# Two-layer graph network with a mixer and experts: when VectorE and TensorE read a turn's window positions and counts

## Chip, cores, metric

The kernel runs on one core of a Trainium2 chip. The metric is the device time of one execution in microseconds (us), the median of the runs.

## What is computed

The input is a graph of 12500 nodes with 256 features and 212500 edges sorted by destination. The rows are normalised, two graph layers gather a row for each edge, weigh it and sum by destination, a linear-attention mixer runs on the normalised rows, and a layer of eight experts closes. Cut to what the change touches:

```python
def _gcn_layer(x, W, b, edge_weight, edge_src, edge_dst):
    support = x @ W
    msgs = support[edge_src] * edge_weight[:, None]
    agg = jax.ops.segment_sum(msgs, edge_dst, num_segments=N_NODES)
    return agg + b
h = jax.nn.elu(_gcn_layer(x, W1, b1, edge_weight, src, dst))
h = jax.nn.elu(_gcn_layer(h, W2, b2, edge_weight, src, dst))
...
xn = _layernorm(x, axis=-1)
x = x + gnn(xn) + mix(xn)
x = x + ffn(_layernorm(x, axis=-1))
```

## The kernel before

`program` (at the end of the file) runs four parts one after the other: `gather` for layer one, `gather` for layer two, `route` and `experts`. The change is in `gather`, which serves both layers.

A layer's edges are cut into 104 **turns** of 2048 edges (16 slots of 128). The text numbers the turns of a layer from 0, t = 2i + u, where u is the half of the double buffers. A turn goes through these engines:

- **GpSimd** (`fetch`, L593) issues 16 indirect DMAs, one a slot, each of which brings 128 rows of `xn` (layer one) or `h` (layer two) into `rows[:, u]`. Before it starts a turn it waits for `idx_loaded[u]` (SyncE's load of the indices) and for `rows_used[u]`.
- **VectorE** (`take`, L625 to L632) copies the turn's relative destinations and weights and makes `sel` (`selection`, L530 to L534): 16 `tensor_scalar` operations on 128x64, one a slot, that hold the weight of an edge in the column of its destination and zero elsewhere. `take(t + 1)` is called in turn t, one turn ahead.
- **TensorE** (`window_products`, L519 to L528) multiplies rows and `sel`, four groups of four slots a turn, into the PSUM tile `sums`. Its first product of turn t raises `rows_used` of the other half (L795 hands it over), which lets GpSimd start the fetch of turn t + 1. Group g waits for `rows_loaded[u][g]`; the first group also waits for `turn_added` of the turn before, since `sums` has no second buffer.
- **VectorE** adds each group's sums into `agg` at the window's start `low[g]` (`add_window`, L536 to L538), once TensorE has raised `summed` for the turn, and then raises `turn_added` (L702).

Beside the gather the engines carry other work in each turn, written into the order by hand: `mix` (keys and values in layer one, the attention of one 128-row tile a turn in layer two) and `dense` (the linear part, eight turns behind the gather; in layer two also a layernorm and the gate's logits). In layer one the first 14 turns are **early**: the rows come from the unnormalised `x`, and VectorE (`row_statistics`, `row_finish`, `tile_statistics`, `tile_finish`, L302 to L338) and ScalarE (`normalise`, L356 to L362) normalise them in place before TensorE uses them, and normalise `x` into `xn` beside that. In an early turn t, VectorE's order is: finish of the turn's last row groups, `take(t + 1)`, `tile_statistics`, the two loads, the adds, and then the statistics of the first groups of turn t + 1. In a later turn it is: `take(t + 1)`, `mix` and `dense`, the two loads, the adds. Early turns are written out in full; most others are in a loop with two turns a pass.

Of the kernel before, what the change touches and what calls it, by code (L numbers as in the profile page):

```python
# [89 lines left out]
def load_values(nc, engine, of, most):  # L90

    return nc.values_load_multi_w_load_instructions(of, engines=(engine,), min_val=0, max_val=most)[1]  # L92
# [369 lines left out]
def gather(nc, m, layer, source, mixer, denser, opens=False):  # L462
# [4 lines left out]
    with ExitStack() as ctx:  # L467
# [47 lines left out]
        def is_early(i, u):  # L515

            return opens and isinstance(i, int) and 2 * i + u < EARLY
# [9 lines left out]
                        last.then_inc(before, 1)  # L527
            return last  # L528

        def selection(u):  # L530
            for k in range(SLOTS):
                last = nc.vector.tensor_scalar(sel[:, u, k, :], m.cols[:, :], rel_now[:, u, k:k + 1],  # L532
                                               wgt_now[:, u, k:k + 1], ALU.is_equal, ALU.mult)
            return last  # L534
# [5 lines left out]
        with nc.Block(f"gather{layer}") as block:  # L540
# [81 lines left out]

            @block.vector
            def _(dve):
                def take(t, u):  # L625

                    nc.vector.tensor_copy(rel_now[:, u, :], m.dst_rel[:, bass.ds(t * SLOTS, SLOTS)]
                                          ).then_inc(rel_ready, 1)
                    nc.vector.tensor_copy(wgt_now[:, u, :], m.wgt[:, bass.ds(t * SLOTS, SLOTS)]
                                          ).then_inc(rel_ready, 1)  # L630
                    dve.wait_ge(rel_ready, 2 * t + 2)
                    selection(u).then_inc(sel_ready, 1)  # L632

                if opens:
                    start.dve_spans(dve)
                    start.tile_statistics(dve, 0)
                    start.tile_statistics(dve, 1)
                    start.tile_finish(dve, 0)
                    start.tile_finish(dve, 1)
                    start.dve_tables(dve)  # L640
                take(0, 0)
                mix.dve_begin(dve)
                if opens:
                    start.row_statistics(dve, 0, 0)
                    start.row_statistics(dve, 0, 1)
                    start.row_finish(dve, 0, 0)
                    start.tile_statistics(dve, 2)
                    start.row_finish(dve, 0, 1)
                    start.row_statistics(dve, 0, 2)
                    start.tile_finish(dve, 2)  # L650
                else:
                    nc.vector.memset(m.agg[:, 0, :], 0.0).then_inc(agg_zeroed, 1)
                dense.dve_begin(dve)
                wait_apart(dve, agg_zeroed, 2, m.passed)

                def turn(i, u):
                    t = 2 * i + u
                    is_open = is_early(i, u)
                    dense.dve(dve, i, u, 0)
                    mix.dve(dve, i, u, 0)  # L660
                    if is_open:
                        start.row_finish(dve, t, 2)
                        mix.dve(dve, i, u, 1)
                        start.row_statistics(dve, t, 3)
                        mix.dve(dve, i, u, 2)
                        start.row_finish(dve, t, 3)
                        dense.dve(dve, i, u, 2)
                    if not before_first(i, u, 1):
                        dve.wait_ge(summed, t)
                        dve.sem_inc(m.passed, 1)  # L670
                    take(t + 1, 1 - u)
                    if is_open:
                        start.tile_statistics(dve, ln_units_of(t)[0])
                    else:
                        mix.dve(dve, i, u, 1)
                        dense.dve(dve, i, u, 1)
                        mix.dve(dve, i, u, 2)
                        dense.dve(dve, i, u, 2)
                    low = load_values(nc, mybir.EngineType.DVE, m.table[0:1, bass.ds(t, 1), 0:TURN], N - 1)  # L679
                    first, end = load_values(nc, mybir.EngineType.DVE, m.table[0:1, bass.ds(t, 1), TURN:TURN + 2], NP)  # L680
                    wait_apart(dve, summed, t + 1, m.passed)
                    for g in range(TURN):
                        if g or not before_first(i, u, 1):
                            dve.wait_ge(added, t * TURN + g)
                        add_window(g, low[g]).then_inc(added, 1)
                    wait_apart(dve, added, t * TURN + TURN, m.passed)
                    with dve.If(first < end):
                        with dve.Fori(first, end) as w:

                            nc.vector.tensor_scalar(rel_now[:, u, :], rel_now[:, u, :], float(-WIN), None,  # L690
                                                    ALU.add).then_inc(further_step, 1)
                            dve.wait_ge(further_step, further_steps * w + 1)
                            selection(u).then_inc(further_sel, 1)
                            dve.wait_ge(further_sum, w + 1)
                            for g in range(TURN):
                                at = low[g] + (w - first + 1) * WIN

                                inside = at <= SPARE
                                at = dve.snap(inside * at + (1 - inside) * SPARE).with_bounds(min_val=0, max_val=SPARE)
                                add_window(g, at).then_inc(further_step, 1)  # L700
                                wait_apart(dve, further_step, further_steps * w + g + 2, m.passed)
                    dve.sem_inc(turn_added, 1)  # L702
                    mix.dve(dve, i, u, 3)
                    if is_open:
                        before, between = ln_units_of(t)
                        start.tile_finish(dve, before)
                        start.row_statistics(dve, t + 1, 0)
                        start.row_statistics(dve, t + 1, 1)
                        start.row_finish(dve, t + 1, 0)
                        start.tile_statistics(dve, between)  # L710
                        start.row_finish(dve, t + 1, 1)
                        start.row_statistics(dve, t + 1, 2)
                        start.tile_finish(dve, between)
                    if opens and isinstance(i, int) and t == TURNS - 4:
                        start.dve_scales(dve)

                two_by_two(dve, loops, turn, peeled)
                mix.dve_end(dve)
                dense.dve_end(dve)
                if opens:  # L720
                    start.dve_end(dve)
# [52 lines left out]
            def _(pe):  # L774
# [7 lines left out]

                def turn(i, u):
                    t = 2 * i + u
                    first, end = load_values(nc, mybir.EngineType.PE, m.table[0:1, bass.ds(t, 1), TURN:TURN + 2], NP)  # L785
                    mix.pe(pe, i, u, 0)
                    if not before_first(i, u, 1):
                        wait_apart(pe, turn_added, t, m.pe_passed)
                    wait_apart(pe, sel_ready, t + 1, m.pe_passed)
                    for g in range(TURN):  # L790
                        if is_early(i, u):
                            pe.wait_ge(start.unit_normed, start.number["rows", t, g] + 1)
                        elif g % SUB == 0:
                            pe.wait_ge(rows_loaded[u][g // SUB], 16 * GROUP * SUB * (i + 1))
                        past = rows_used[1 - u] if g == 0 and not before_first(i, u, 1) else None  # L795
                        last = window_products(g, u, past)
                        if g < TURN - 1:
                            mix.pe(pe, i, u, 1 + g)
                        if g == TURN - 2:
                            dense.pe(pe, i, u)  # L800
                    last.then_inc(summed, 1)
                    with pe.If(first < end):
                        with pe.Fori(first, end) as w:
                            pe.wait_ge(further_sel, w + 1)
                            for g in range(TURN):
                                last = window_products(g, u, None)
                            last.then_inc(further_sum, 1)
                    mix.pe(pe, i, u, TURN)
# [1445 lines left out]
```

## Time and profile before

| | |
|---|---|
| median of 3 runs | 5081.67 us (5080.75 to 5083.9) |
| the profiled execution | 5074.46 us |
| its span, first to last instruction | 5072.8 us |
| granted TensorE clock, mean | 0.835 |
| TensorE busy / VectorE busy / GpSimd busy | 81% / 53% / 69% |

The profile's times are from the span's start. Layer one's turns begin with the span and end at about 2241 us, where GpSimd issues layer two's first DMA; layer two's last adds are at 4363 us; routing and experts fill the rest. The granted clock is TensorE's: 1.0 is 2.4 GHz, 0.5 is 1.2 GHz. An engine's "idle before" a group of instructions is put down to a releaser; "issue" means that it waited for nothing that the profile shows as a wait, for instance for its own sequencer.

### The profile page before, as it was taken

Reading aid. Unit: us, or ns where it says so; the run is one execution under the profiler, and the core shown is the slowest. Engines: PE = TensorE matmul, PEld = TensorE weight load, DVE = VectorE, ACT = ScalarE, POOL = GpSimd, SP = SyncE. Lnnn points to the kernel's source line nnn. Section 1 sums busy time; section 2 is a strip of 40 time slices with the busy share of each in tenths; the row PEclk is TensorE's granted clock in tenths of the full one; section 3 lists DMA queues with packets and bytes.
Section 4 is the critical chain, followed back from the end, with each engine's and each line's share of the span. In section 5 each row is a group of like instructions: output and inputs, shape, how many; then the busy total and the mean of one; then the engine's idle time right before and its main releaser. Section 6 shows DMA issues by size and latency. Waiting matters only on the chain. (4 is left out here: it accounts for less than half of the span.)

```text
span 5072.8 us, 87798 instructions
## 1 busy us (share of the span) xinstructions
PE 4119.9 (81%) x24996; PEld 3740.8 (74%) x24997; DVE 2663.8 (53%) x9762; ACT 1049.0 (21%) x3047; POOL 3478.7 (69%) x3763
## 2 busy tenths in 40 slices
PE   3547777778777777769889888899889998689998
PEld 3446777667766767668888888888888887468887
DVE  5654333333333333345677666666666665554444
ACT  6552101001000100011222222222222221241111
POOL 4546777777777777767777777777777777235554
PEclk7667767777777776659999999999999998699999
DMA  5543444444444444434555555555545555322222
GB/s 180 165 132 113 118 119 118 117 119 118 117 118 118 117 118 118 133 99 121 144 148 149 152 151 148 147 145 150 151 144 147 146 149 151 98 73 73 73 73 69
DMA packets 353609, 639.48 MB, mean 126 GB/s; under 512 B 104669, under 2 KB 229470, under 8 KB 353374
## 3 DMA queue, kind: packets, MB, share of 16 engines
q0 software_dynamic: 171648, 468.94, 32.7%
q1 hardware_dynamic: 178086, 155.32, 9.6%
q10 hardware_dynamic: 3744, 13.63, 0.7%
q8 instruction: 63, 1.03, 0.1%
q14 instruction: 68, 0.56, 0.0%
HBM read 548.72 MB, written 88.87 MB: 126 GB/s over the span
## 5 line engine op out<-in xcount | busy, mean ns | idle before, releaser
L524 PEld LDWEIGHTS sums<-sel,rows 128*128 128x128 f32 x13312 | 1918.5, 226 | 855.1 <-DMA rows<-xn,idx 323.2
L524 PE MATMUL sums<-sel,rows 128*128 128x64 f32 x13312 | 1939.9, 310 | 731.7 <-DVEq L702 295.9
L593 POOL DMA_INDIRECT rows<-h,idx x1632 | 1558.2, 955 | 514.1 <-issue 496.7
L593 POOL DMA_INDIRECT rows<-xn,idx x1440 | 1366.8, 949 | 448.2 <-issue 438.3
L532 DVE TENSOR_SCALAR sel<-cols,rel_now,wgt_now 128x64 f32<-128x64 f32 x3360 | 778.7, 339 | 7.8
L538 DVE TENSOR_TENSOR agg<-agg,sums 128x128 f32 x832 | 240.5, 289 | 784.4 <-issue 457.6
L851 DVE TENSOR_TENSOR pre<-z,b_g 128x256 f32<-128x256 f32 x98 | 41.6, 425 | 515.1 <-PE z L846 515.1
L593 POOL DMA_INDIRECT rows<-in_x,idx x192 | 181.9, 947 | 175.4 <-issue 175.4
L2057 PE MATMUL e_hidden_ps<-tokens_t,w 128*128 128x256 f32 x1248 | 278.0, 381 | 0.9 <-ACT tokens_t L2081 0.9
L2069 PE MATMUL y_ps<-w,e_hidden 128*128 128x256 f32 x1248 | 277.1, 380 | 0.0
L1228 PE MATMUL hidden_ps<-xt,w 128*128 128x128 f32 x1568 | 250.3, 283 | 18.5 <-ACT msg_t L1349 18.0
L2057 PEld LDWEIGHTS e_hidden_ps<-tokens_t,w 128*128 128x128 f32 x1248 | 238.6, 191 | 34.1 <-ACT tokens_t L2081 1.3
L2069 PEld LDWEIGHTS y_ps<-w,e_hidden 128*128 128x128 f32 x1248 | 235.1, 191 | 30.6
L1228 PE MATMUL hidden_ps<-msg_t,w 128*128 128x128 f32 x1568 | 239.9, 276 | 0.0
L1228 PEld LDWEIGHTS hidden_ps<-xt,w 128*128 128x128 f32 x1568 | 208.7, 194 | 35.7 <-ACT msg_t L1349 35.7
L1188 PE MATMUL row_ps<-w,hidden 128*128 128x256 f32 x784 | 213.7, 422 | 0.0
L1228 PEld LDWEIGHTS hidden_ps<-msg_t,w 128*128 128x128 f32 x1568 | 207.6, 193 | 0.0
L1029 PE MATMUL kv_proj<-w_k,kv_xt 128*128 128x256 f32 x392 | 198.0, 661 | 0.0
L1255 ACT ACTIVATE ln_var<-var 128x1 f32<-128x1 f32 x196 | 39.8, 203 | 719.0 <-DVE var L1237 719.0
L1047 DVE TENSOR_SCALAR k_min<-kv_proj 128x256 f32<-128x256 f32 x98 | 41.6, 425 | 263.0 <-PE kv_proj L1029 263.0
L1188 PEld LDWEIGHTS row_ps<-w,hidden 128*128 128x128 f32 x784 | 162.7, 218 | 22.6
L1215 PE MATMUL row_ps<-w_m,msg_t 128*128 128x256 f32 x392 | 116.1, 420 | 65.6 <-ACT msg_t L1340 65.5
(228 smaller groups left out, 5157.7 us busy)
## 6 DMA issues: line engine op xcount, KB each, us to landing
rows<-h,idx POOLq DMA_INDIRECT x1632
rows<-xn,idx POOLq DMA_INDIRECT x1440
w<-in_ffn_w SPq DMA_DIRECT2D x16, 1024.0 KB, 7.8
ln_tiles<-in_x SPq DMA_DIRECT2D x26, 512.0 KB, 3.7
xn<-ln_tiles ACTq DMA_DIRECT2D x26, 512.0 KB, 3.1
kv_tile<-xn SPq DMA_DIRECT2D x98, 128.0 KB
h<-h_rows SPq DMA_DIRECT2D x98, 128.0 KB, 2.0
tile<-xn SPq DMA_DIRECT2D x98, 128.0 KB
```

What stands on the lines that cost most here:

```text
L524: last = nc.tensor.matmul(sums[:, g, h, :], rows[:, u, k, h * P:(h + 1) * P], sel[:, u, k, :], start=(c == 0), stop=(c == GROUP - 1))
L532: last = nc.vector.tensor_scalar(sel[:, u, k, :], m.cols[:, :], rel_now[:, u, k:k + 1], wgt_now[:, u, k:k + 1], ALU.is_equal, ALU.mult)
L538: return nc.vector.tensor_tensor(window, window, sums[:, g, :, :], ALU.add)
L593: nc.gpsimd.indirect_dma_start(out=rows[:, u, k, :], out_offset=None, in_=source, in_offset=bass.IndirectOffsetOnAxis(ap=of[:, u, k:k + 1] ...
L851: nc.vector.tensor_tensor(pre[:, :], z, b_g1[:, :], ALU.add).then_inc(pre_ready, 1)
L1029: last = nc.tensor.matmul(proj[n][:, 0, :], xt[:, k, :], w[:, k, :], start=(k == 0), stop=(k == KD - 1))
L1047: nc.vector.tensor_scalar(k_min[:, :], proj[0][:, 0, :], 0.0, None, ALU.min).then_inc(k_min_ready, 1)
L1188: last = nc.tensor.matmul(row_ps[1], hidden[:, o, :], m.w_2[:, o, :], start=(o == 0), stop=(o == F1 // P - 1))
L1215: last = nc.tensor.matmul(row_ps[0], msg_t[:, k, :], m.w_m[:, k, :], start=(k == 0), stop=(k == KD - 1))
L1228: last = nc.tensor.matmul(hidden_ps[:, o, :], m.w_1[:, k, o * P:(o + 1) * P], of, start=(k == 0), stop=(k == 2 * KD - 1))
L2057: last = nc.tensor.matmul(hidden_ps[f % HB], m.w1[u][:, k, f * P:(f + 1) * P], tokens_t[:, k, :], start=(k == 0), stop=(k == KD - 1))
L2069: last = nc.tensor.matmul(y_ps[tt], hidden[:, f, tt * P:(tt + 1) * P], m.w2[u][:, f, :], start=(f == 0), stop=(f == FC - 1))
```

## The change

`take` gets the two loads as functions. VectorE now makes slots 0 to 7 of the selection, reads `low`, makes slots 8 to 15, and reads `first` and `end`; the loads ahead of the adds go. TensorE reads its two counts behind the products of its first group. The first call, `take(0, 0)`, is ahead of the turns and stays as it was. Nothing that is computed changes.

```diff
-        def selection(u):
-            for k in range(SLOTS):
+        def selection(u, first=0, end=SLOTS):
+            for k in range(first, end):
...
-                def take(t, u):
+                def take(t, u, loads=None):
...
                     dve.wait_ge(rel_ready, 2 * t + 2)
-                    selection(u).then_inc(sel_ready, 1)
+                    if loads is None:
+                        selection(u).then_inc(sel_ready, 1)
+                        return None
+                    selection(u, 0, SLOTS // 2)
+                    low = loads[0]()
+                    selection(u, SLOTS // 2, SLOTS).then_inc(sel_ready, 1)
+                    return low, loads[1]()
...
+                    def load_low():
+                        return load_values(nc, mybir.EngineType.DVE, m.table[0:1, bass.ds(t, 1), 0:TURN], N - 1)
+
+                    def load_further():
+                        return load_values(nc, mybir.EngineType.DVE, m.table[0:1, bass.ds(t, 1), TURN:TURN + 2], NP)
...
-                    take(t + 1, 1 - u)
+                    low, (first, end) = take(t + 1, 1 - u, (load_low, load_further))
                     if is_open:
                         start.tile_statistics(dve, ln_units_of(t)[0])
                     else:
...
-                    low = load_values(nc, mybir.EngineType.DVE, m.table[0:1, bass.ds(t, 1), 0:TURN], N - 1)
-                    first, end = load_values(nc, mybir.EngineType.DVE, m.table[0:1, bass.ds(t, 1), TURN:TURN + 2], NP)
                     wait_apart(dve, summed, t + 1, m.passed)
...
                 def turn(i, u):
                     t = 2 * i + u
-                    first, end = load_values(nc, mybir.EngineType.PE, m.table[0:1, bass.ds(t, 1), TURN:TURN + 2], NP)
                     mix.pe(pe, i, u, 0)
...
                         last = window_products(g, u, past)
+                        if g == 0:
+                            first, end = load_values(nc, mybir.EngineType.PE,
+                                                     m.table[0:1, bass.ds(t, 1), TURN:TURN + 2], NP)
```

VectorE, an early turn of layer one, from the selection for the next turn to the first add, before:

```order
L532 TENSOR_SCALAR sel<-cols,rel_now,wgt_now 128x64 x16
L308 BN_STATS unit_stats<-ln_tiles 128x6 x4
L312 BN_AGGR unit_mv<-unit_stats 128x2 x4
L92 TENSOR_LOAD table
L92 ISA x8
L92 TENSOR_LOAD table
L92 ISA x4
L538 ISA
L538 TENSOR_TENSOR agg<-agg,sums 128x2x64
```

and with the change (the file is 13 lines longer behind the edit):

```order
L532 TENSOR_SCALAR sel<-cols,rel_now,wgt_now 128x64 x8
L92 TENSOR_LOAD table
L92 ISA x8
L532 TENSOR_SCALAR sel<-cols,rel_now,wgt_now 128x64 x8
L92 TENSOR_LOAD table
L92 ISA x4
L308 BN_STATS unit_stats<-ln_tiles 128x6 x4
L312 BN_AGGR unit_mv<-unit_stats 128x2 x4
L538 ISA
L538 TENSOR_TENSOR agg<-agg,sums 128x2x64
```

The first load (`low`) and its eight instructions now divide the selection, the second stands ahead of the statistics (`unit_stats`), and nothing of them is left ahead of the add.

VectorE, a turn of layer two's loop with the change, from the selection to the attention's message (`den`, `inv`, `msg`), which TensorE waits for:

```order
L532 TENSOR_SCALAR sel<-cols,rel_now,wgt_now 128x64 x8
L92 ISA
L92 TENSOR_LOAD table
L92 ISA x8
L532 TENSOR_SCALAR sel<-cols,rel_now,wgt_now 128x64 x8
L92 ISA
L92 TENSOR_LOAD table
L92 ISA x4
L1291 TENSOR_SCALAR den<-num_ps 128x8
L1294 RECIPROCAL inv<-den 128x8
L1296 TENSOR_TENSOR msg<-num_ps,inv 128x256
```

Before, the 16 operations of the selection stood together and `den` came right behind them; the two loads stood behind the turn's last operation, `logits`, and ahead of the first add, some 50 instructions later.

TensorE, layer two's loop, from the last products of a turn (`hidden_ps`) to the next turn's second group, before:

```order
L1228 MATMUL hidden_ps<-msg_t,w 128x128 x2
L92 ISA
L92 TENSOR_LOAD table
L92 ISA x4
L524 MATMUL sums<-sel,rows 128x64 x8
L1202 MATMUL num_ps<-kv,q_min 128x132 x2
L1188 MATMUL row_ps_2<-w,hidden 128x256 x4
L524 MATMUL sums<-sel,rows 128x64 x8
```

and with the change:

```order
L1241 MATMUL hidden_ps<-msg_t,w 128x128 x2
L524 MATMUL sums<-sel,rows 128x64 x8
L92 ISA
L92 TENSOR_LOAD table
L92 ISA x4
L1215 MATMUL num_ps<-kv,q_min 128x132 x2
L1201 MATMUL row_ps_2<-w,hidden 128x256 x4
L524 MATMUL sums<-sel,rows 128x64 x8
```

The load of the counts moved from ahead of the first group's eight products to behind them, ahead of `num_ps`.

## Rows read from the trace of the kernel before

**Rows 1.** Stretches: length, busy us of PE, PEld, DVE, ACT, POOL, granted clock, DMA.
```profile
60.00:412.00 352.00, 172.03 (x971) 157.39 (x969) 210.52 (x973) 196.96 (x497) 182.27 (x193) 0.65 0.44 142
412.00:2217.00 1805.00, 1400.63 (x7349) 1270.92 (x7349) 641.68 (x2451) 176.89 (x533) 1366.43 (x1440) 0.71 0.42 119
...
2430.00:2610.00 180.00, 161.95 (x1234) 150.03 (x1234) 125.38 (x471) 41.95 (x143) 136.42 (x144) 0.99 0.51 148
...
3264.00:4250.00 986.00, 884.30 (x6538) 826.59 (x6537) 677.06 (x2557) 222.77 (x769) 734.84 (x770) 0.96 0.51 148
```
**Rows 2.** GpSimd's DMA issues in 60-412, 431-2217, 3264-4250: busy, mean ns, idle before.
```profile
L593 POOL DMA_INDIRECT rows<-in_x,idx x192 | 181.9, 947 | 175.4 <-issue 175.4
...
L593 POOL DMA_INDIRECT rows<-xn,idx x1425 | 1352.6, 949 | 434.1 <-issue 434.1
...
L593 POOL DMA_INDIRECT rows<-h,idx x770 | 735.7, 955 | 251.5 <-issue 242.0 <-DMA idx<-in_src 6.4 <-PE sums L524 3.0
```
**Rows 3.** Order of time, turns 5 and 6 of layer one: start, length, instruction, idle before.
```profile
180.46 3.68 PE L524 MATMUL sums<-sel,rows 128*128 128x64 f32 x16 [11.60 <-ACT rows L360]
...
181.95 0.94 POOL L593 DMA_INDIRECT rows<-in_x,idx  x1 [6.86 <-issue]
...
190.85 3.68 DVE L532 TENSOR_SCALAR sel<-cols,rel_now,wgt_now 128x64 f32<-128x64 f32 x16
...
195.89 0.38 DVE L312 BATCH_NORM_AGGREGATE unit_mv<-unit_stats 128x2 f32<-128x6 f32 x4
...
199.37 1.55 DVE L538 TENSOR_TENSOR agg<-agg,sums 128x128 f32 x4 [3.10 <-issue]
...
207.95 1.97 PE L524 MATMUL sums<-sel,rows 128*128 128x64 f32 x8 [12.58 <-ACT rows L360]
```
**Rows 4.** Who waited, 60-411: engine, line, releaser, total us, times, longest.
```profile
DVE agg L538 <- issue: 36.8, 13, 3.5
```
**Rows 5.** VectorE in order of time, turn 13 of layer one.
```profile
422.63 3.74 DVE L532 TENSOR_SCALAR sel<-cols,rel_now,wgt_now 128x64 f32<-128x64 f32 x16
427.38 1.55 DVE L538 TENSOR_TENSOR agg<-agg,sums 128x128 f32 x4 [1.01 <-issue]
```
**Rows 6.** VectorE's loads in 422-427.2 and 167-175: ns min/median/max, first to last start.
```profile
L92 DVEq SEQ_ASSERT  x6: 23/23/33, 425.1 to 427.1; - x6
...
L92 DVEq TENSOR_LOAD <-table x2: 529/754/980, 423.9 to 426.0; - x2
...
L92 DVEq TENSOR_LOAD <-table x2: 354/446/537, 169.0 to 170.5; - x2
```
**Rows 7.** VectorE's adds in turn 37 of layer two, in order of time.
```profile
3018.25 1.56 DVE L538 TENSOR_TENSOR agg<-agg,sums 128x128 f32 x4 [3.56 <-issue]
```
**Rows 8.** Who waited, 3264-4250 (turns 50 to 97 of layer two).
```profile
DVE agg L538 <- issue: 165.7, 49, 3.9
```
**Rows 9.** Who waited, 2430-2610 (turns 9 to 17 of layer two).
```profile
PEld sums L524 <- DMA rows<-h,idx: 11.1, 9, 2.0
```
**Rows 10.** TensorE's groups in order of time: turns 14, 15, 18 and 50 of layer two.
```profile
2536.06 1.89 PE L524 MATMUL sums<-sel,rows 128*128 128x64 f32 x16
...
2551.54 1.97 PE L524 MATMUL sums<-sel,rows 128*128 128x64 f32 x16 [0.34 <-DVEq L702]
...
2555.58 1.89 PE L524 MATMUL sums<-sel,rows 128*128 128x64 f32 x16
...
2612.71 2.07 PE L524 MATMUL sums<-sel,rows 128*128 128x64 f32 x16 [1.22 <-DVEq L702]
...
2618.45 1.89 PE L524 MATMUL sums<-sel,rows 128*128 128x64 f32 x16
...
3266.41 1.99 PE L524 MATMUL sums<-sel,rows 128*128 128x64 f32 x16 [1.93 <-DVEq L702]
```
**Rows 11.** TensorE's load of the counts ahead of turn 38 of layer two.
```profile
L92 PEldq SEQ_ASSERT  x2: 18/18/18, 3018.2 to 3018.5; - x2
L92 PEldq TENSOR_LOAD <-table x1: 541/541/541, 3017.4 to 3017.4; - x1
```

## Prediction

> **What bounds the kernel now.** I read the stretches first, then GpSimd's issues, then the order of time in one turn of each kind, then the waits. A stretch with no busy engine at the top is bound by the pace of something, and GpSimd shows it. Between 431 and 2217 us its 1425 issues take 1352.6 us and the idle time between them 434.1 us, 0.305 us each with no longer wait [rows 2]: (1352.6 + 434.1) / 1425 = 1.254 us an issue, 16 a turn, 20.06 us a turn. So layer one from turn 15 on runs at GpSimd's pace; TensorE and VectorE are ahead of it, and no instruction that they save there counts. Two stretches leave that pace.
>
> The first is turns 0 to 13 of layer one. GpSimd's 192 issues in 60-412 us have 175.4 us of idle time [rows 2], 192 x 0.305 = 58.5 of it the usual spacing and the rest waits of 7 to 30 us at the turns' starts: its fetch of turn 6 starts at 181.95 after 6.86 us idle, 1.49 us behind TensorE's first product of turn 5 at 180.46 [rows 3], which frees the buffer. TensorE in turn came out of 11.60 us idle there, and 12.58 at turn 6, both times for rows that ScalarE had to normalise. These rows wait for VectorE: selection 190.85 to 194.53, statistics to 196.27, 3.10 us of nothing, adds 199.37 to 200.92, and only behind the adds the statistics of the next turn's first rows, so TensorE begins turn 6 at 207.95, 27.5 us after turn 5 [rows 3]. VectorE's own order is a link of that chain, and the reads of the table stand in it: what VectorE waits for ahead of the adds is "issue", its sequencer, 36.8 us in 13 turns, 2.8 us each [rows 4].
>
> The second is turns 50 to 97 of layer two. There 770 issues have 251.5 us of idle time [rows 2]; at 0.305 each it would be 234.5, so GpSimd waited 17.0 us. TensorE's first group of turn 50 starts at 3266.41, that of turn 18 at 2612.71 [rows 10]: 32 turns in 653.7 us, 20.43 us each, 0.37 more than GpSimd's 20.06. So TensorE and VectorE fall behind from turn 18 on, use up the buffer's lead by turn 50, and then GpSimd waits for them. VectorE has no slack in this loop: behind its last operation its sequencer works for 3.56 us before the adds of turn 37 [rows 7], 165.7 us in 49 turns, 3.38 each [rows 8], and TensorE's next first group waits for the adds' `turn_added` (1.93 us idle at turn 50) [rows 10].
>
> **Part one: the reads ahead of the adds go.** In turns 0 to 12 of layer one this frees the 36.8 us of [rows 4]. Turn 13 has no statistics behind its selection, and shows what the new order will look like: the selection runs from 422.63 to 426.37 and its adds start at 427.38, 1.01 us idle [rows 5], with the first read started at 423.9 and the second at 426.0 [rows 6]. So the sequencer handed over all 16 operations within 423.9 - 422.63 = 1.27 us, 0.08 us each, and did its reads while the engine worked through its queue.
>
> **Part two: the reads inside the selection cost something there.** Eight operations are handed over in 0.63 us; then comes the first read with its four values, 423.9 to 426.0 = 2.1 us where the load takes 0.98, 169.0 to 170.5 = 1.5 us where it takes 0.35 [rows 6] (the two alternate from turn to turn); operation 9 can start 2.77 or 2.15 us after the first. The engine finishes its first eight in 8 x 3.68 / 16 = 1.84 us [rows 3], so it idles 0.93 or 0.31 us. The second read, 426.0 to 427.1 = 1.1 us [rows 6], is covered by the other eight (1.84 less 0.63 for handing over = 1.2 us). In the 13 turns 6 x 0.93 + 7 x 0.31 = 7.8 us. Ahead of the adds there stay some semaphore and address steps: the adds of turn 13 start 0.28 us behind the last of the reads' steps [rows 5, 6]; I take 0.2 x 13 = 2.6 us.
>
> Sum for the early turns: 36.8 - 7.8 - 2.6 = 26.4 us. Nothing takes the place of it: the adds also need TensorE's last group, and the 1.8 us of statistics still lie between the selection and them; the fetch of a turn needs its 20 us of a 27-us turn, which becomes 25; the first rows needed are GpSimd's earliest. Bounds: all of 36.8 if the selection does not grow, and 0 if the engine empties for each read.
>
> From turn 15 of layer one to its end the saving is carried along unchanged by GpSimd's pace; the longer selection there lies beside GpSimd's issues.
>
> **Part three: layer two.** VectorE's loop becomes 20.43 - 3.38 + 0.6 (mean of 0.93 and 0.31) + 0.2 = 17.9 us. But `msg` stands right behind the selection, and TensorE's turn waits for it, so TensorE's own turn is next: from second group to second group 2555.58 - 2536.06 = 19.52 us [rows 10], with 11.1 / 9 = 1.2 us a turn of wait for rows in that stretch [rows 9], so 18.3 us, and 18.9 if the whole 0.6 is added at `msg`. Both are under 20.06. GpSimd then sets the pace in turns 50 to 97 too, as it does in turns 9 to 17, and the 17.0 us go. Bounds: 0, if the loop stays at 20.4, and 17.0; I take 17.0, as both loops clear 20.06 by over 1 us.
>
> What could stand against that is TensorE's clock, since it now waits for rows in each turn. In turns 9 to 17, where it did so nine times [rows 9], it was granted 0.99, against 0.96 in turns 50 to 97 [rows 1]; in layer one it waits more and has 0.71 [rows 1]. I follow the nearest stretch, turns 9 to 17, which has the same work and the same pace.
>
> The Trainium skill, "TensorE: Matmul & The Clock Gate", section "HAM oscillation — how this bites in real kernels", says of a kernel whose matmuls wait for a DMA at each tile that every tile then starts at the throttled clock. By that rule the sum would be that of the third rival below and not mine; turns 9 to 17 speak against it here, layer one for it.
>
> **Part four: TensorE's counts.** Ahead of turn 38 of layer two the read ran from 3017.4 to 3018.5, 1.1 us [rows 11], beside the last products of the turn, so taking it away there saves nothing. Behind the first group it lies beside that group's 1.97 us [rows 10]; early in layer one the group takes 3.68 us [rows 3]. Zero; if its cover were gone, 1.1 us a turn on TensorE alone, which in layer two would make 18.9 into 20.0, still not over GpSimd's pace.
>
> **Sum.** 26.4 + 17.0 = 43.4 us. The profiled execution took 5074.46 us, the median of the runs shown is 5081.67, 7.2 above; the same saving from the median gives **5038.3 us**.
>
> **Rivals.**
> (1) *Only the early turns gain.* TensorE's turn, with `msg` later and the read behind the first group, may stay near 20.4 in layer two; it has no more than 1.1 us to give. Against it: the 3.4 us that VectorE gives back. Time: 5081.67 - 26.4 = 5055.3.
> (2) *The change doesn't do what it says.* If a read amid the selection holds the engine for as long as it held the adds, the selection grows by the 2.8 us that the adds gain, and both loops stay as long as they were. For it: in each other turn the first read alone takes 2.1 us. Against it: turn 13, where the engine ran through ten operations meanwhile [rows 5, 6]. Time: about 5081, within 0.2%.
> (3) *Slower by TensorE's clock.* Between the first and second group turn 18 took 2618.45 - 2612.71 = 5.74 us, turn 15 took 2555.58 - 2551.54 = 4.04 [rows 10]: a fall to the lower clock there costs 1.7 us. With one such fall in every turn behind the wait for rows, TensorE's turn is 18.9 + 1.7 = 20.6; with the counts' read uncovered as well 21.7. It decides from 20.06 on: over turns 9 to 97 that is 89 x 0.54 = 48 us to 89 x 1.64 = 146 us against my forecast, so 5086 to 5184. For it: layer one's 0.71. Against it: turns 9 to 17, and that a slower TensorE waits less.
> (4) *More than forecast.* The selection does not grow and the adds follow at once: 36.8 + 17.0, 5027.9.
>
> **How the numbers follow.** Forecast, with its errors of some 8 us either way: 0.66. Rival 1, or a part of layer two's gain: 0.17. Rival 2: 0.09. Rival 3: 0.04. Rival 4 and below: 0.04. The likeliest case gives 5038.3. The range goes from rival 4's 5028 up to 5060, which takes in rival 1; it leaves out the other two and the edges, under 2 in 10. A measurement of this kernel can tell 0.2%, some 10 us, from no change: faster 0.66 + 0.17 + 0.04 = 0.87, same 0.09, slower 0.04.
>
> **What would show it.** Right: VectorE's idle time ahead of the adds in 60-400 us falls from 36.8 to about 3 us; the selection of those turns takes 4.0 or 4.6 us, with the gap between operations 8 and 9; GpSimd's first gapless turn starts some 26 us earlier; its idle time in layer two is 0.305 an issue throughout, and TensorE waits for rows in nearly every turn there. Wrong: selections of 6 us (rival 2); GpSimd still waiting at turns' starts in layer two (rival 1); a granted clock well under 0.96 between 2500 and 4200 us with TensorE's turns over 20.06 (rival 3).

## The result and the profile after

| | before | after |
|---|---|---|
| median of 4 runs each, us | 5081.73 (5080.75 to 5083.9) | 5021.93 (5020.7 to 5026.25) |
| the profiled execution, us | 5074.46 | 5022.62 |
| its span, us | 5072.8 | 5020.9 |

The ratio is 0.9883, 95% interval 0.9866 to 0.99, and the medians are 59.8 us apart, where 43.4 were forecast; 5021.93 us lies below the lower end of the forecast's range, 5028.0. Between the two profiled executions it is 51.8 us; the profiled execution of before was 7.3 us faster than its median, that of after 0.7 us slower. GpSimd's issues cut both spans into pieces:

| piece of the span | before, us | after, us | difference |
|---|---|---|---|
| start to GpSimd's first issue of turn 15 | 431.65 | 396.00 | -35.65 |
| from there to layer one's last issue | 1785.12 | 1782.96 | -2.16 |
| to layer two's first issue | 24.46 | 24.51 | +0.05 |
| layer two's issues | 2112.08 | 2097.85 | -14.23 |
| behind them | 719.47 | 719.62 | +0.15 |

So the gain lies in the two places of the forecast, early turns and layer two. In the early turns the forecast, 26.4 us, was 9 us too small.

**Early turns.** Below are GpSimd's issues of after in 56-376, 396-2181 and 3228-4200 us, one answer each (busy time, mean ns of one issue, then the idle time before them).

```profile
L593 POOL DMA_INDIRECT rows<-in_x,idx x192 | 181.6, 946 | 142.4 <-issue 142.4
```
```profile
L593 POOL DMA_INDIRECT rows<-xn,idx x1424 | 1349.5, 948 | 433.7 <-issue 433.7
```
```profile
L593 POOL DMA_INDIRECT rows<-h,idx x771 | 738.3, 958 | 234.9 <-issue 229.7 <-DMA idx<-in_src 5.2
```

The same 192 early issues have 142.4 us of idle time where they had 175.4 [rows 2], 33.0 less. TensorE's first groups of turns 5 and 6, in order of time, show it turn by turn:

```profile
168.22 3.68 PE L524 MATMUL sums<-sel,rows 128*128 128x64 f32 x16 [9.06 <-ACT rows L360]
...
192.53 3.68 PE L524 MATMUL sums<-sel,rows 128*128 128x64 f32 x16 [9.34 <-ACT rows L360]
```

They are 24.3 us apart, against 27.5 [rows 3]; from turn 0 to turn 13 it is 25.2 a turn on average, before 28.0: 2.8 less, as much as the stall of the reads was [rows 4]. Among the waits of 56-376 us there is no longer one of an add for "issue"; what is left of the adds' waits is this:

```profile
DVE agg L538 <- DVE agg L538: 0.4, 2, 0.2
```

VectorE's read of `low` takes 0.35 us in one turn (the short load) and 0.97 us in the next (the long load). VectorE in order of time, in turn 4 of after (selection of turn 5, short load) and in turn 5 (selection of turn 6, long load):

```profile
154.29 3.70 DVE L532 TENSOR_SCALAR sel<-cols,rel_now,wgt_now 128x64 f32<-128x64 f32 x16
157.92 1.39 DVE L308 BATCH_NORM_STATS2 unit_stats<-ln_tiles 128x6 f32<-128x256 f32 x4
159.34 0.38 DVE L312 BATCH_NORM_AGGREGATE unit_mv<-unit_stats 128x2 f32<-128x6 f32 x4
159.64 1.52 DVE L538 TENSOR_TENSOR agg<-agg,sums 128x128 f32 x4
```
```profile
178.26 1.90 DVE L532 TENSOR_SCALAR sel<-cols,rel_now,wgt_now 128x64 f32<-128x64 f32 x8
180.46 1.87 DVE L532 TENSOR_SCALAR sel<-cols,rel_now,wgt_now 128x64 f32<-128x64 f32 x8 [0.30 <-issue]
182.25 1.40 DVE L308 BATCH_NORM_STATS2 unit_stats<-ln_tiles 128x6 f32<-128x256 f32 x4
183.68 0.38 DVE L312 BATCH_NORM_AGGREGATE unit_mv<-unit_stats 128x2 f32<-128x6 f32 x4
183.97 1.52 DVE L538 TENSOR_TENSOR agg<-agg,sums 128x128 f32 x4
```

With the short load the selection is as long as it was (3.70 us); with the long one there is a gap of 0.30 us ahead of operation 9. The adds follow the statistics at once, 1.64 us behind the selection, where 4.2 to 5.1 lay before. Forecast were gaps of 0.31 and 0.93 us, and 0.2 us ahead of the adds. Over turns 0 to 12 together, the adds came 38.0 us nearer to the ends of the selections (21.1 us behind them, 59.1 before), and the 13 selections grew by 3.0 us (51.0 us, 48.0 before): 35.0 us net, close to the piece's 35.65. VectorE's reads in 178-184 us tell why (durations in ns: least, median, most; first and last start):

```profile
L92 DVEq FUSED_REGOPS  x6: 183/183/190, 179.3 to 181.6; - x6
L92 DVEq SEQ_ASSERT  x6: 23/23/23, 179.6 to 181.8; - x6
L92 DVEq TENSOR_LOAD <-table x2: 526/758/989, 178.3 to 180.7; - x2
```

The first read starts at 178.306, 0.04 us behind the first of the eight operations and not 0.63: all eight stood in the engine's queue already. The second ends at 181.8, before the selection does.

**Layer two.** GpSimd's 771 issues in turns 50 to 97 have 234.9 us of idle time, 0.305 each: no wait is left, where 17.0 us were [rows 2]. TensorE and VectorE now wait for it and for each other; from the list of waits in 3228-4200 us:

```profile
DVE agg L538 <- PE sums L524: 95.8, 38, 4.5
PEld sums L524 <- DMA rows<-h,idx: 87.7, 62, 2.4
```

In 38 of the turns VectorE now comes to the adds ahead of TensorE's sums, where its own sequencer held the adds up for 3.38 us a turn [rows 8], and TensorE waits for the rows. The granted clock in the stretches that answer to [rows 1] (it is the last but two of the columns):

```profile
396.00:2181.00 1785.00, 1392.66 (x7271) 1262.43 (x7270) 633.63 (x2409) 169.18 (x513) 1349.55 (x1424) 0.70 0.41 119
2394.00:2574.00 180.00, 167.39 (x1236) 157.35 (x1235) 129.22 (x482) 43.55 (x143) 136.35 (x144) 0.94 0.52 148
3228.00:4200.00 972.00, 896.80 (x6529) 838.24 (x6528) 682.52 (x2545) 233.27 (x767) 737.36 (x771) 0.93 0.51 149
```

It fell from 0.99 to 0.94 in turns 9 to 17 and from 0.96 to 0.93 in turns 50 to 97, where the forecast went by 0.99; that was too little to bring TensorE's turn over GpSimd's 20.06 us.

### The profile page after: what moved, and what is told of

It is laid out like the page before. It is cut to its first block and busy times, and to the rows that moved or that the text cites. A ratio compares the mean times of both kernels' runs of the same rounds, so it can differ in the third digit from the quotient of the medians.

```text
span 5020.9 us, 87881 instructions
## 1 busy us (share of the span) xinstructions
PE 4163.2 (83%) x24996; PEld 3782.1 (75%) x24997; DVE 2681.1 (53%) x9762; ACT 1071.3 (21%) x3047; POOL 3478.5 (69%) x3763
## 5 line engine op out<-in xcount | busy, mean ns | idle before, releaser
L524 PE MATMUL sums<-sel,rows 128*128 128x64 f32 x13312 | 1977.3, 313 | 702.1 <-DMA rows<-xn,idx 287.3
L532 DVE TENSOR_SCALAR sel<-cols,rel_now,wgt_now 128x64 f32<-128x64 f32 x3360 | 792.5, 337 | 62.0 <-issue 53.8
L593 POOL DMA_INDIRECT rows<-in_x,idx x192 | 181.6, 946 | 142.4 <-issue 142.4
L1241 PE MATMUL hidden_ps<-xt,w 128*128 128x128 f32 x1568 | 266.5, 297 | 1.1 <-ACT msg_t L1362 0.9
L1241 PE MATMUL hidden_ps<-msg_t,w 128*128 128x128 f32 x1568 | 251.6, 286 | 0.0
L1241 PEld LDWEIGHTS hidden_ps<-xt,w 128*128 128x128 f32 x1568 | 231.3, 212 | 11.0 <-ACT msg_t L1362 11.0
L1241 PEld LDWEIGHTS hidden_ps<-msg_t,w 128*128 128x128 f32 x1568 | 220.7, 204 | 0.0
L1201 PE MATMUL row_ps<-w,hidden 128*128 128x256 f32 x784 | 185.3, 379 | 0.0
L879 ACT ACTIVATE exps<-pre 128x256 f32<-128x256 f32 x98 | 40.8, 416 | 634.8 <-DVE pre L864 634.8
L2099 ACT ACTIVATE e_hidden<-e_hidden_ps,b 128x256 f32<-128x256 f32 x156 | 73.8, 473 | 425.3 <-PE e_hidden_ps L2070 425.3
```

What stands on the lines that cost most here:

```text
L524: last = nc.tensor.matmul(sums[:, g, h, :], rows[:, u, k, h * P:(h + 1) * P], sel[:, u, k, :], start=(c == 0), stop=(c == GROUP - 1))
L593: nc.gpsimd.indirect_dma_start(out=rows[:, u, k, :], out_offset=None, in_=source, in_offset=bass.IndirectOffsetOnAxis(ap=of[:, u, k:k + 1] ...
L1201: last = nc.tensor.matmul(row_ps[1], hidden[:, o, :], m.w_2[:, o, :], start=(o == 0), stop=(o == F1 // P - 1))
L1241: last = nc.tensor.matmul(hidden_ps[:, o, :], m.w_1[:, k, o * P:(o + 1) * P], of, start=(k == 0), stop=(k == 2 * KD - 1))
L2099: nc.scalar.activation(hidden[:, f, :], hidden_ps[f % HB], ACT.Relu, bias=m.b1[u][:, f:f + 1]).then_inc(by_act, 1)
```

## The experiments

Two things were open: whether the early turns give some 35 us, the whole stall, or the 26 of the forecast; and where the 8.0 us come from by which the medians differ more than the profiled executions. The first four runs share their runs of the kernel before (median 5085.02), so do the next four (5078.35) and the last four (5083.9). Line numbers move by a few with each edit. Where a saving in us is given beside a ratio, it is the ratio times that median; the medians themselves can differ by 1 to 3 us more or less.

**before_again**: the kernel before, without an edit.

> The kernel before once more, for a second trace of it. Its profiled run of before took 5074.5 us and its other runs 5080.8 to 5083.9. Theory A: what differs from run to run is how long GpSimd waits at the turns' starts in layer two (17.0 us in the profiled run); a run of 5082 us shows about 24 us there. Theory B: the 7 us lie elsewhere, and GpSimd waits 17 us again.

Measured: 5083.06 us, ratio 0.9999 (0.999 to 1.0008); its profiled execution took 5083.98, 9.5 more than the first one. GpSimd's issues in layer two, 2430-3264 and 3264-4250 us:

```profile
L593 POOL DMA_INDIRECT rows<-h,idx x658 | 628.1, 955 | 206.4 <-issue 198.8 <-DMA idx<-in_src 4.6 <-PE sums L524 3.0
```
```profile
L593 POOL DMA_INDIRECT rows<-h,idx x770 | 737.2, 957 | 249.8 <-issue 240.7 <-DMA idx<-in_src 6.4 <-PE sums L524 2.7
```

Over the whole of layer two GpSimd waited 21.1 us here (what its gaps exceed 0.305 us by), 16.3 in the first profile; in the other kernels below that leave layer two as it was, 17.9 (`pe_only`), 20.3 (`early_turns`) and 24.0 (`layer_one_rest`). So the execution on which the forecast's 17.0 rests waited least of five, and a usual one has 20 us for the change to take. Of the 9.5 us these waits are 4.8; 5.3 are in layer one's steady turns, whose issues came a little slower (1790.4 us, not 1785.1); the rest of layer two and what follows it took 2.6 more, and the early turns 3.1 less (GpSimd begins turn 15 at 428.58 us, not 431.65). The theory that larger waits make up the whole difference is half right, and a single piece can differ by 3 to 7 us between two executions of the same kernel.

**early_turns**: VectorE's reads amid the selection in the early turns alone; TensorE as before. The divided `take` and the two functions are those of the change.

```diff
-                    take(t + 1, 1 - u)
+                    amid = is_open
+                    if amid:
+                        low, (first, end) = take(t + 1, 1 - u, (load_low, load_further))
+                    else:
+                        take(t + 1, 1 - u)
...
+                    if not amid:
+                        low = load_low()
+                        first, end = load_further()
```

> VectorE's reads are amid the selection in the 14 early turns of layer one alone; all others, and TensorE's, stay where they were. Theory A (the queue takes eight operations at once, so the first read begins with the first operation, and the adds follow at once): 35 us less than before, selections of 3.7 and 4.1 us. Theory B (the prediction's working): 26 us less, selections of 4.0 and 4.6 us. In both, GpSimd still waits 17 to 25 us at turns' starts in layer two.

Measured: 5045.7 us, ratio 0.9928 (0.9915 to 0.9942), 36.6 us (the medians differ by 39.3). GpSimd's early issues in 60-376 us:

```profile
L593 POOL DMA_INDIRECT rows<-in_x,idx x192 | 182.0, 948 | 138.8 <-issue 138.8
```

That is, as it happens, also 36.6 us less idle time than before [rows 2]. The early turns give their whole stall, not 26 us, which would be a ratio of 0.9949 and outside the interval.

**layer_two**: the same edit with `amid = not opens`, so in layer two alone.

> VectorE's reads are amid the selection in layer two alone. Theory A: GpSimd's waits in layer two go wholly, 17 to 24 us less than before by what before has in the same kind of run; the early turns of layer one as before, 36 to 37 us of idle time ahead of their adds. Theory C (layer two gains nothing by itself): 0.

Measured: 5064.92 us, ratio 0.9963 (0.9949 to 0.9976), 18.8 us (the medians differ by 20.1). In 3264-4250 us GpSimd has no wait left (783 x 0.305 = 238.8):

```profile
L593 POOL DMA_INDIRECT rows<-h,idx x783 | 748.1, 955 | 238.5 <-issue 229.1 <-DMA idx<-in_src 9.1 <-PE sums L524 0.3
```

With the 36.6 of the early turns that makes 55.4 us; the two parts add up to the gain within their intervals.

**pe_only**: TensorE's part alone; the load moves from the turn's start to behind `window_products` of the first group, as in the change.

```diff
-                    first, end = load_values(nc, mybir.EngineType.PE, m.table[0:1, bass.ds(t, 1), TURN:TURN + 2], NP)
...
+                        if g == 0:
+                            first, end = load_values(nc, mybir.EngineType.PE,
+                                                     m.table[0:1, bass.ds(t, 1), TURN:TURN + 2], NP)
```

> TensorE's read behind its first group alone; VectorE as before. Theory A: 0, within 5 us either way, as the read was beside the last products of the turn and is now beside the first group. Theory D (the read delays or speeds layer two's turns): 1.1 us a turn from turn 18 of layer two on, some 80 us either way.

Measured: 5082.22 us, ratio 0.9997 (0.9988 to 1.0006), an interval of some 4.5 us either way: no cost of TensorE's read shows in either place.

**after_again**: the changed kernel.

> The changed kernel once more, on the chip of the next three, as their measure: 0.985 to 0.990 of before in every theory. GpSimd has no waits at the turns' starts in layer two.

Measured: 5020.72 us, ratio 0.9885 (0.987 to 0.99); the yardstick for the next three.

**split10**, **split4**: the first read behind ten, or four, operations of the selection instead of eight; the edit, of split10, is against the changed kernel.

```diff
-                    selection(u, 0, SLOTS // 2)
+                    selection(u, 0, 10)
...
-                    selection(u, SLOTS // 2, SLOTS).then_inc(sel_ready, 1)
+                    selection(u, 10, SLOTS).then_inc(sel_ready, 1)
```

> The first read behind ten operations of the selection in place of eight. Theory A (the queue takes some ten operations at once): the first read still begins with the first operation, ten operations last 2.23 us and cover its 2.1, the selection is 3.7 us in all turns, and layer one's early turns save 2 to 3 us more than with eight. Theory B (each operation costs 0.08 us to hand over): the read begins 0.8 us after the first operation, the selection is 4.4 us in the turns with a long load and 3.7 in the others, and the time is that of the changed kernel or 1 us more.

Measured: 5023.53 us, ratio 0.9889 (0.9874 to 0.9904). VectorE in order of time, and its loads, in a turn with the long load:

```profile
177.60 3.73 DVE L532 TENSOR_SCALAR sel<-cols,rel_now,wgt_now 128x64 f32<-128x64 f32 x16
```
```profile
L92 DVEq TENSOR_LOAD <-table x2: 528/750/973, 177.6 to 180.0; - x2
```

The read starts 0.03 to 0.11 us behind the first operation, and in all early turns but one the gap is gone, as expected. The 2 to 3 us that this should save were not to be seen; the interval is wider than they are.

> The first read behind four operations. Theory A: the read begins 0.04 us after the first operation; four operations last 0.9 us and cover less than half of it; the selection takes 4.9 us in turns with a long load, 4.3 in the others; in 13 early turns that is 12 us more than the changed kernel; layer two stays at GpSimd's pace. Theory B: the read begins 0.3 us after the first operation, the selection takes 5.2 and 4.6 us, 16 us more than the changed kernel.

Measured: 5032.78 us, ratio 0.9908 (0.9893 to 0.9923), 12 us over `after_again`. The same turn:

```profile
181.04 0.98 DVE L532 TENSOR_SCALAR sel<-cols,rel_now,wgt_now 128x64 f32<-128x64 f32 x4
183.21 2.76 DVE L532 TENSOR_SCALAR sel<-cols,rel_now,wgt_now 128x64 f32<-128x64 f32 x12 [1.18 <-issue]
```

Four operations run out while the read goes on. Cover that is missing is paid in the early turns, as much of it as theory A had (12 us); in layer two, where the selections are longer as well (some 5.05 and 4.43 us), GpSimd still has next to no waits (1.5 us in all).

**reads_first**: both reads ahead of `take`, with nothing of the selection in the engine's queue; the edit is against the changed kernel, and TensorE's read stays behind its first group.

```diff
-                    low, (first, end) = take(t + 1, 1 - u, (load_low, load_further))
+                    low = load_low()
+                    first, end = load_further()
+                    take(t + 1, 1 - u)
```

> Both reads ahead of the copies and the selection, where VectorE's queue is empty; the way ahead of the adds is free as in the changed kernel. Theory A (the saving comes from the queued operations that cover the reads, not from the free way ahead of the adds): the selection starts 2.5 to 3.2 us later in each early turn and nothing is saved there; layer two's loop stays at 20.4 us: the time of before within 10 us, or longer, as the attention's message comes 3 us later. Theory E (what counts is that turn_added comes at once behind the products): most of the changed kernel's saving stays, 40 us or more.

Measured: 5363.38 us, ratio 1.0563 (1.0549 to 1.0578): 285 us slower than before. Theory E is refuted; theory A had allowed that it might be longer, for the late message, but named no such size. The early turns are as long as before: there the reads need the queued operations as cover. It is layer two, whose turns take 23.9 us. Its clock in 3000-3500 us, then VectorE and TensorE in order of time in one turn:

```profile
3000.00:3500.00 500.00, 460.10 (x2844) 428.94 (x2843) 299.32 (x1110) 99.70 (x336) 319.27 (x335) 0.78 0.44 127
```
```profile
3014.16 0.42 DVE L1479 TENSOR_TENSOR pre<-z_xf,b_g 128x256 f32<-128x256 f32 x1 [2.61 <-PE z_xf L1474]
...
3023.49 0.17 DVE L627 COPY rel_now<-dst_rel 128x16 f32 x1 [3.24 <-issue]
```
```profile
3004.18 0.44 PE L1224 MATMUL turn_ps<-ident,msg 128*128 128x128 f32 x2 [0.77 <-DVE msg L1298]
...
3005.76 2.07 PE L1230 MATMUL row_ps<-w_m,msg_t 128*128 128x256 f32 x4 [0.93 <-ACT msg_t L1355]
3007.63 3.52 PE L524 MATMUL sums<-sel,rows 128*128 128x64 f32 x16
```

VectorE stands 3.24 us for the reads, so the message comes later; TensorE waits 0.77 us for it (1.18 in other turns) and 0.93 for its transpose, and then runs at the lower of its levels: the third group takes 3.52 us, in after 1.89, and `row_ps` 2.07, in after 1.13. From the start of `row_ps` to the end of `z_xf` are 8.4 us, in after 4.4. That makes `z_xf` late, for which VectorE then waits 2.61 us more, each turn. In after TensorE waits 0.24 us ahead of `row_ps`, and not for the message. The granted clock is 0.78 against 0.96 before. That these waits are what lowers the clock is read from the order of the rows; it was not tried apart.

**split12**, **split16**: the first read behind twelve operations, and both reads behind all sixteen.

> The first read stands behind twelve operations of the selection instead of eight; nothing else differs from the changed kernel. Theory A (VectorE's sequencer hands about ten operations over at once and then one for each that the engine finishes, 0.23 us): the first read of an early turn starts 0.04 us behind the first operation with a cut at eight or ten, and about 2 x 0.23 = 0.4 us behind it with a cut at twelve; the selection stays at 3.7 us. Theory B (each operation takes 0.08 us to hand over, the step of my prediction): the read starts 12 x 0.08 = 0.95 us behind the first operation. The time: within 0.2% of the changed kernel, ratio 0.988 to 0.991.

Measured, in one execution alone and so without a ratio: 5025.37 us. In the early turns the read starts 0.03 to 0.18 us behind the first operation, and the selection takes 3.7 us:

```profile
174.00 3.69 DVE L532 TENSOR_SCALAR sel<-cols,rel_now,wgt_now 128x64 f32<-128x64 f32 x16
```
```profile
L92 DVEq TENSOR_LOAD <-table x2: 531/752/972, 174.2 to 176.4; - x2
```

> Both reads stand behind the whole selection, ahead of the statistics (early turns) or of the attention's message (layer two). Theory A: the first read starts about 6 x 0.23 = 1.3 us behind the first operation and has its steps done 2.8 (short load) to 3.4 us (long load) behind it, the second read 1.1 us later, 3.9 to 4.5; the engine's queue runs out at 3.7 us, so the selection takes 3.7 us and the operation behind it starts 0.2 to 0.9 us late. In 14 early turns that is 3 to 12 us, given back as 0 to 7 us, since the cut at ten showed that some of such a delay costs nothing: ratio 0.988 to 0.991. Layer two stays at GpSimd's pace with no waits, as the message comes under 1 us later than in the changed kernel. Theory B: the same start of the read, since both give 1.3 us there. What it would refute: a gain that needs the read in the midst of the selection at all.

Measured: 5030.95 us, ratio 0.9899 (0.9884 to 0.9914). In the early turns the read starts 1.01 to 1.24 us behind the first operation, 1.01 in half of them:

```profile
179.43 3.68 DVE L532 TENSOR_SCALAR sel<-cols,rel_now,wgt_now 128x64 f32<-128x64 f32 x16
183.84 1.40 DVE L308 BATCH_NORM_STATS2 unit_stats<-ln_tiles 128x6 f32<-128x256 f32 x4 [0.72 <-issue]
```
```profile
L92 DVEq TENSOR_LOAD <-table x2: 534/751/968, 180.4 to 182.6; - x2
```

Operations start 0.223 us apart, so five have started by 1.01 us and 16 - 5 = 11 still stand in the queue; in three of the early turns, and in turn 13 of the kernel before (1.27 us [rows 5, 6]), it is six, which leaves ten. With twelve, all are handed over when the first one starts: eleven stand behind it. So theory A holds, with ten to eleven places; theory B's 0.95 us for twelve does not. And nearly all of the gain stays when no read stands in the midst of the selection: what counts is that operations are queued ahead of the reads and other work than the adds behind them.

**layer_one_rest**: the edit of `early_turns` with `amid = opens and not is_open`.

> The reads go amid the selection only in layer one's turns from 14 on; early turns, layer two and TensorE's order are as before. My theory: GpSimd's issues set the pace there (20.06 us a turn), so nothing changes: ratio 0.998 to 1.002, layer one's turns 15 to 103 in 1783 to 1791 us. Rival (the adds are on the path there too): VectorE frees some 3 us a turn in 89 turns, so 100 us or more less.

Measured: 5081.25 us, ratio 0.9999 (0.999 to 1.0008). GpSimd sets the pace there, and the reads are off the path; its issues in 431-2215 us are the same as in [rows 2]:

```profile
L593 POOL DMA_INDIRECT rows<-xn,idx x1424 | 1350.5, 948 | 433.6 <-issue 433.6
```

**dve_only**: VectorE's part of the change alone; against the changed kernel, TensorE's read goes back to the turn's start.

```diff
+                    first, end = load_values(nc, mybir.EngineType.PE, m.table[0:1, bass.ds(t, 1), TURN:TURN + 2], NP)
                     mix.pe(pe, i, u, 0)
...
-                        if g == 0:
-                            first, end = load_values(nc, mybir.EngineType.PE,
-                                                     m.table[0:1, bass.ds(t, 1), TURN:TURN + 2], NP)
```

> VectorE's part of the change alone; TensorE reads its counts ahead of its first group, as before. My theory: all of the gain is VectorE's: ratio 0.987 to 0.991, GpSimd without waits in layer two. Rival (TensorE's read matters once VectorE no longer sets the loop's length): GpSimd waits in layer two again, at least 5 us of them, and the ratio is over 0.990.

Measured: 5025.32 us, ratio 0.9889 (0.9874 to 0.9904), with no waits of GpSimd in layer two. The whole gain, as far as the interval tells, is VectorE's. No version of these is measurably faster than the changed kernel.

## Why the prediction was wrong in size

The miss is 59.8 - 43.4 = 16.4 us. By the pieces above it is 9.3 in the early turns (35.65 for 26.4), 8.0 by which the medians differ more than the two profiled executions, 2.2 in layer one's steady turns, and -2.8 in layer two; -0.2 lies between and behind the layers.

The traces of the other runs hold the same pieces and give a steadier measure than one pair. GpSimd begins turn 15 at 430.9 us in the mean of the five kernels whose early turns are as before (428.6 to 432.3: `before`, `before_again`, `layer_two`, `pe_only`, `layer_one_rest`) and at 393.8 in the four that have the change there (392.8 to 396.0: `after`, `after_again`, `early_turns`, `dve_only`): 37.1 us. Layer two's issues take 2116.7 us in the five without the change there (2112.1 to 2118.8) and 2098.0 in the four with it (2097.5 to 2098.9): 18.7 us. So the two places give 55.8 us for the 43.4 of the forecast: 10.7 of the miss are the early turns, 1.7 layer two. The 4.0 that are left lie within the ratio's interval, some 8 us either way.

- **Part one held.** The stall ahead of the adds was on the path, and all 36.8 us of it were to be had (the adds came 38.0 us nearer to the selections).
- **Part two failed: the reads inside the selection were charged 7.8 us, at 0.08 us for each operation handed over.** That price came from turn 13, where sixteen operations were handed over in 1.27 us. They are not handed over at a rate: `split12` and `split16` show that ten to eleven are taken at once, and that the time until the read is the time in which the engine starts enough of the others. So eight cost 0.02 to 0.04 us, not 0.63. With the short load there was mostly no gap and with the long one mostly 0.30 us, once 0.64 (0.31 and 0.93 forecast); the 13 selections grew by 3.0 us where 7.8 were charged. The Trainium skill, "Advanced Engine Details and Errata", section "Engine Queue Depths", gives VectorE a queue of eight on trn2. By that rule the change's cut at eight is taken at once, as it was; but the cuts at twelve and sixteen show ten to eleven places for these operations, and the measurement decides. The 0.2 us a turn ahead of the adds, 2.6 us of the sum, did not come either: in turn 13 nothing stood between selection and adds, in the others the statistics do, and the sequencer is done before they are. The bound "all of 36.8 if the selection does not grow" was in the text, but as a rival with 0.04.
- **Part three held in mechanism.** GpSimd's waits went to zero, as the 17.0 us said; the piece gained 14.2 in this pair, since the issues of this execution were a little slower (958 ns in turns 50 to 97, before 955). In the other four kernels the waits are 17.9 to 24.0 us, so this term is nearer to 19 than to 17: 18.7 by the mean of the traces, 18.8 by `layer_two` alone. What it took for granted of the clock did not hold: it went by 0.99, and 0.93 to 0.94 came, which still left TensorE's turn under 20.06 us.
- **Part four held**: `pe_only` 0.9997, `dve_only` as fast as the change.
- **The sum's last step was loose.** The saving of one execution was carried over to a median 7.2 us above it, as if the two differed only in what the change leaves alone. Some 4 of those us were waits of the kind that the change removes (16.3 us of them in that execution, 19.9 in the mean of the five); by `before_again`, others can lie in layer one's steady turns, which the change leaves alone. No run splits the 7.2 us more finely.
- **Rivals.** Rival 4 came nearest: its 53.8 us from the profiled execution give 5020.7, where the changed kernel's took 5022.62. Rivals 1 and 2 fell with `early_turns` and `layer_two`. Rival 3 did not come in the changed kernel: the clock was 0.93 to 0.94 with TensorE waiting for rows in most turns, so the rule of the Trainium skill that was cited with it ("TensorE: Matmul & The Clock Gate", section "HAM oscillation — how this bites in real kernels") did not decide here. `reads_first` has what that rival described, a turn over 20.06 us with a lower clock in every turn (0.78); there the waits ahead of the slow stretch are for a late message and its transpose, not for a DMA.

## What to carry to other kernels

In this kernel a read into registers cost its engine only what the queue could not cover: with eight to twelve operations queued ahead of it next to nothing, with four 12 us in all, with none the whole saving and more. So put such a read behind queued operations, and not ahead of an operation on which another engine hangs. When one row allows two readings, a rate (0.08 us an operation) or a depth (ten or eleven at once), work out the term by both and let the range hold both. And ask whether the profiled execution is a usual one: if it lies below the runs' median, the waits that a change removes may be larger in the others.

## What the runs showed of the hardware

- VectorE's sequencer ran ten to eleven operations of 128x64 ahead of the one that was running. In the early turns a register read behind up to twelve of them started within 0.02 to 0.18 us of the first operation, behind sixteen 1.01 to 1.24 us after it.
- VectorE's read of four values took about 0.35 us in every other turn, and 0.97 us or more (up to 1.9) in the turns between, in every kernel here; the read of two mostly took 0.53. Why the first one alternates was not tried.
- Moving 3 us of reads ahead of the selection cost 285 us. TensorE's granted clock was 0.78 in layer two, before 0.96, with waits of 0.8 to 1.2 us in the midst of the turn; waits of up to 1.9 us at the turn's start in the kernel before [rows 10] went with 0.96. What makes the one place worse than the other is open.
